# Edge-sum and attention loops written out, one weighing instruction and one one-hot instruction per attention batch

**Profile.** One profiled execution on the slowest core, in us unless ns is written; L12 is line 12 of the kernel. 1 busy time (PEld: TensorE's weight loads), 2 busy tenths in 40 slices (PEclk: granted clock), 3 DMA queues, 4 the chain that ended last, 5 costly groups with the idle time before them and its releaser, 6 DMA issues.

```text
span 13041.7 us, 161763 instructions
## 1 busy us (share of the span) xinstructions
PE 6390.7 (49%) x36085; PEld 5468.9 (42%) x36086; DVE 5818.9 (45%) x16151; ACT 1935.1 (15%) x4835; POOL 8453.6 (65%) x8396
## 2 busy tenths in 40 slices
PE   0189721455555569994444444344344443444443
PEld 0188621244444447774333333333333333333333
DVE  8444400123333341125555555555555555555555
ACT  0188300044444420000000000000000000000000
POOL 1777777377777720004777777577777757777776
PEclk8555765766666669996555555555555555555555
DMA  8143421222222217762222222222222222222222
GB/s 268 24 96 96 128 70 40 60 53 53 53 53 53 53 28 232 243 213 75 62 62 62 62 62 62 52 63 62 63 62 63 63 54 61 63 62 63 62 63 55
DMA packets 1052791, 1035.16 MB, mean 79 GB/s; under 512 B 641834, under 2 KB 758358, under 8 KB 1052336
## 3 DMA queue, kind: packets, MB, share of 16 engines
q1 hardware_dynamic: 704544, 611.05, 15.8%
q0 software_dynamic: 264160, 337.47, 12.6%
q10 hardware_dynamic: 83664, 82.78, 1.9%
HBM read 935.74 MB, written 96.55 MB: 79 GB/s over the span
## 4 chain that ended last, share of the span: by engine, by line
POOL 63%; issue 21%; PE 9%; DVE 3%; ACTq 2%; DMA 1%; POOLq 0%; DVEq 0%; ACT 0%; SPq 0%; PEldq 0%
POOL sb_HG L571 50%; POOL edge_counts L635 12%; PE sums L977 3%; ACTq L660 2%; PE psA L977 1%; PE psB L977 1%; PE psC L977 1%; PE psD L977 1%; PE psA L857 1%; PE psD L891 0%; PE psD L867 0%; DVE sb_ACC L1969 0%; PE psC L867 0%; DMA edge_counts<-sb_LW 0%; PE psB L883 0%
## 5 line engine op out<-in xcount | busy, mean ns | idle before, releaser
L571 POOL DMA_INDIRECT sb_HG<-attention_table,sb_NOW x4992 | 5207.1, 1043 | 1571.7 <-issue 1520.4
L909 PE MATMUL sums<-sb_HG 128*128 128x100 f32 x9984 | 2105.7, 403 | 485.7 <-DVE sb_HG L1946 462.4
L909 PEld LDWEIGHTS sums<-sb_HG 128*128 128x128 f32 x9984 | 2039.7, 314 | 512.5 <-issue 499.6
L635 POOL DMA_INDIRECT edge_counts<-sb_HG x1625 | 1629.8, 1003 | 765.1 <-issue 495.2
L571 POOL DMA_INDIRECT sb_HG<-feature_table,sb_NOW x1612 | 1521.2, 944 | 556.4 <-issue 491.0
L1969 DVE TENSOR_TENSOR sb_ACC<-sb_ACC,sums 128x100 f32 x4992 | 1273.4, 255 | 1075.1 <-PE sums L909 378.4
L919 PEld LDWEIGHTS sums<-sb_HG 128*128 128x128 f32 x6656 | 1303.7, 295 | 372.0 <-issue 371.9
L919 PE MATMUL sums<-sb_HG 128*128 x6656 | 1320.8, 380 | 199.4 <-DVE sb_ACC L1502 120.6
L1502 DVE TENSOR_TENSOR sb_ACC<-sb_ACC,sums 128x97 f32 (+1 forms) x3328 | 849.4, 255 | 678.3 <-DVE sb_ACC L1502 156.3
L774 ACT ACTIVATE psC<-sb_SB 128x128 f32<-128x128 f32 x156 | 43.8, 281 | 6680.5 <-DVE sb_SB L1922 6680.5
L1094 PE MATMUL psD<-sb_ident,sb_SB 128*128 128x128 f32 x156 | 74.0, 475 | 1889.9 <-DVE sb_SB L1850 1889.9
(11 more groups left out here) (445 smaller groups left out, 9457.4 us busy)
## 6 DMA issues: line engine op xcount, KB each, us to landing
sb_HG<-edge_counts SPq DMA_DIRECT2D x1152, 256.0 KB, 3.4
sb_H<-rel_rows SPq DMA_DIRECT2D x312, 512.0 KB, 3.8
sb_HG<-attention_table,sb_NOW POOLq DMA_INDIRECT x4992
sb_HG<-in_edge_attr_dram SPq DMA_DIRECT2D x201, 384.0 KB
edge_counts<-sb_LW ACTq DMA_DIRECT2D x12, 6272.0 KB, 42.5
edge_counts<-sb_HG POOLq DMA_INDIRECT x1625
sb_HG<-feature_table,sb_NOW POOLq DMA_INDIRECT x1612, 2.5
sb_EA<-in_edge_attr_dram SPq DMA_DIRECT2D x201, 128.0 KB
```

What stands on the lines that cost most here:

```text
L571: pool.indirect_dma_start(to, None, rows, bass.IndirectOffsetOnAxis(ap=index, axis=0)).then_inc(landed, 16)
L635: pool.indirect_dma_start(every_count, bass.IndirectOffsetOnAxis(ap=slot_of[:, f:f + 1], axis=0), tally[:, f:f + 1], None).then_inc(scatte ...
L909: last = nc.tensor.matmul(bank[:, k // 4, k % 4 * width:(k % 4 + 1) * width], HOT[:, hot, k, :], G[:, slot, k, 0:width], start=True, stop= ...
```

**Timings so far.**

| what | before |
|---|---|
| time, median of 3 runs | 13044.44 us (13031.49 to 13044.54) |
| time of the profiled execution | 13043.55 us |
| its span | 13041.7 us |
| granted TensorE clock, mean | 0.626 |
| busy: POOL / PE / PEld / DVE / ACT | 65% / 49% / 42% / 45% / 15% |
| chain that ended last | POOL 63%, issue 21%, PE 9%, DVE 3%, ACT's queue 2% |
| of it: gathers (L571) / scatter of counts (L635) | 50% / 12% |
| POOL gathers of the second layer (L571, feature_table) | 1612, mean 944 ns, 1521.2 us |
| the three attention layers | about 5982 to 8325, 8400 to 10672 and 10760 to 13019 us |

**Computes.**

```python
h = (x @ W).reshape(N, H, C)
alpha_s = jnp.einsum('nhc,hc->nh', h, a_src)
alpha_d = jnp.einsum('nhc,hc->nh', h, a_dst)
e = jax.nn.leaky_relu(alpha_s[src] + alpha_d[dst], NEG_SLOPE)
m = jax.ops.segment_max(e, dst, num_segments=N)
ex = jnp.exp(e - m[dst])
den = jax.ops.segment_sum(ex, dst, num_segments=N)
alpha = ex / (den[dst] + 1e-16)
msg = h[src] * alpha[:, :, None]
out = jax.ops.segment_sum(msg, dst, num_segments=N)
...
m = h[src] + edge_attr                                   # first layer
aggr = jax.ops.segment_sum(m, dst, num_segments=N_NODES)
...
msg = jax.nn.relu(x[src] + edge_attr @ We + be)          # second layer
aggr = jax.ops.segment_sum(msg, dst, num_segments=x.shape[0])
```

**Patch.** The loops over groups in the first two layers (SyncE's loads, GpSimd's gathers, ScalarE, TensorE, VectorE) and those over pairs of batches in attention become Python loops, so that each engine has every step as an instruction of its own with constant semaphore values. In attention, `weigh` takes the four groups of a batch in one instruction and counts `rows_ready` once. `hot_next(0)` builds the one-hots of all four groups in one instruction, and `hot_next(2)` is gone.

```diff
-                with pool.Fori(0, ROUNDS1) as it:
-                    for slot in range(RING1):
-                        rows(RING1 * it + slot, 2 * it + slot // SIX, slot, U)
-                for g in range(RING1 * ROUNDS1, LOADS):
+                for g in range(LOADS):
                     rows(g, g // SIX, g % RING1, U if g < LOADS - 1 else LAST_LOAD)
 
             def attention_rows(t):
 
-                with pool.Fori(0, BATCHES // 2) as it:
+                for it in range(BATCHES // 2):
...
-            with act.Fori(0, ROUNDS) as it:
-                for j in range(UN):
-                    hot_of(Stage("L0"), j % 2, UN * U * it + U * j, UN * it + j, 2)
+            for g in range(GROUPS):
+                hot_of(Stage("L0"), g % 2, U * g, g, 2)
...
-                        if n % 2 == 0:
-                            pe.wait_ge(SEM["rows_ready"], 4 * it + (t2.base["rows_ready"] + n // 2 + 1))
+                        if n % BG == 0:
+                            pe.wait_ge(SEM["rows_ready"], 2 * it + (t2.base["rows_ready"] + n // BG + 1))
                         segment_group(t2, it, 8, n, n, n, WT)
...
-                with pe.Fori(0, BATCHES // 2 - 1) as it:
+                for it in range(BATCHES // 2):
                     batch(it, 0)
-                    batch(it, 1)
-                batch(BATCHES // 2 - 1, 0)
-                batch(BATCHES // 2 - 1, 1, more=False)
+                    batch(it, 1, more=it < BATCHES // 2 - 1)
...
-            with dve.Fori(0, ROUNDS) as it:
-                for j in range(UN):
-                    add_up(t0, UN * it + j, j % 2, D + 1)
+            for g in range(GROUPS):
+                add_up(t0, g, g % 2, D + 1)
...
                 def hot(it, n):
 
-                    hots(n % 8, 8 * U * it + U * n, 2).then_inc(SEM["hot_built"], 2)
+                    hots(n % 8, 8 * U * it + U * n, BG).then_inc(SEM["hot_built"], BG)
...
                     ask_lane(v.tensor_scalar(diag[:, 0:P], ident[:, :], scan[:, 0:1], None, ALU.mult))
                     adds(4)
-                    hot_next(2)
                     reply()
...
                 def weigh(slot):
-                    rows = G[:, slot:slot + 2, :, 0:D].rearrange("p s k (h c) -> p (s k) h c", h=HEADS)
-                    w = psC[:, 0:P].rearrange("p (t h) -> p t h", h=HEADS)[:, slot % BG * U:(slot % BG + 2) * U, :]
-                    v.tensor_tensor(rows, rows, w.unsqueeze(3).broadcast_to([P, 2 * U, HEADS, C]), ALU.mult)\
+                    rows = G[:, slot:slot + BG, :, 0:D].rearrange("p s k (h c) -> p (s k) h c", h=HEADS)
+                    w = psC[:, 0:P].rearrange("p (t h) -> p t h", h=HEADS)
+                    v.tensor_tensor(rows, rows, w.unsqueeze(3).broadcast_to([P, BT, HEADS, C]), ALU.mult)\
                      .then_inc(SEM["rows_ready"], 1)
...
                     weigh(BG * half)
-                    weigh(BG * half + 2)
-                    adds(1)
                     if more:
                         turned(it, BG * (half + 1))
                         turned(it, BG * (half + 1) + 1)
-                    adds(7)
+                    adds(8)
...
-                with dve.Fori(0, BATCHES // 2 - 1) as it:
-                    batch(it, 0)
-                    batch(it, 1)
-                batch(BATCHES // 2 - 1, 0, last=True)
-                batch(BATCHES // 2 - 1, 1, more=False, last=True)
+                for it in range(BATCHES // 2):
+                    last = it == BATCHES // 2 - 1
+                    batch(it, 0, last=last)
+                    batch(it, 1, more=not last, last=last)
```

More of the change, by code:

```diff
@@ L299, in gnn_kernel @@
             "chase": chase,
-            "attend": segment | {"idx_ready": BATCHES, "rows_ready": GROUPS // 2, "lane_step": LANE_STEPS * BATCHES,
+            "attend": segment | {"idx_ready": BATCHES, "rows_ready": BATCHES, "lane_step": LANE_STEPS * BATCHES,
                                  "lane_ask": LANE_ASKS * BATCHES, "lane_reply": LANE_ASKS * BATCHES,
@@ L444, in load_attrs @@
                 load(1, 1)
[L445 to L450, removed]
+                for g in range(2, LOADS - 1):
+                    emptied(g)
+                    load(g, g % 2)
                 emptied(LOADS - 1)
@@ L464, in load_tiles @@
                 whole = (LOADS - 1) // RING0
[L465 to L468, removed]
+                for g in range(LOADS - 1):
                     load(g, g % RING0)
@@ L511, in load_rows @@
                 sp.wait_ge(rel_ready, 3 + l)
-                with sp.Fori(0, GROUPS // 4) as it:
+                for it in range(GROUPS // 4):
                     for j in range(2):
@@ L778, in exps @@
                     nc.scalar.activation(lone[0:1, 4:8], lone[0:1, 4:8], ACT.Exp).then_inc(SEM["exp_made"], 1)
-                with act.Fori(0, BATCHES // 2) as it:
+                for it in range(BATCHES // 2):
                     exps(0, it)
@@ L1051, in _ @@
             attr_product(0, t.base["attr_in0"] + 16, 1, 0)
-            whole = (LOADS - 2) // UN
-            with pe.Fori(0, whole) as it:
-                for j in range(UN):
-                    turn(UN * it + j, j % 2, UN // 2 * it + ((j + 1) // 2 + 1))
-            for g in range(UN * whole, GROUPS):
+            for g in range(GROUPS):
                 turn(g, g % 2, (g + 1) // 2 + (2 if g + 1 == LOADS - 1 else 1), g + 1 < LOADS, g < LOADS)
@@ L1680, in _ @@
             add_product(0, 0, 0, 0)
[L1681 to L1689, removed]
+            for g in range(GROUPS):
                 if g + 1 < LOADS:
                     add_product(g + 1, (g + 1) // SIX, (g + 1) % SIX, (g + 1) % RING1)
+                if g % SIX == SIX - 2 and g // SIX + 2 < 2 * ROUNDS1 + 2:
+                    sources(g // SIX + 2, g // SIX % 2)
                 add_up(t1, g, g % 2, D)
```

**Outcome.** New time over old: 1.0016, so close to no change.

The changed kernel takes 13064.44 us (median of 34 runs, 13049.19 to 13077.06); the kernel before takes 13044.34 us beside it (34 runs). The ratio is 1.0016, with a 95% interval of 1.0011 to 1.0022: slower by 20 us. The forecast was 13150 us, in a range from 13060 to 13230.

The account below looks back on a forecast made before the run. The prediction took attention to be bound by GpSimd's gathers. The merged one-hots would add 128 us and written-out code take back some 20 us, giving about 13150 us, with a range of 13060 to 13230.

Parts of the forecast that it names:

- the second term: Attention's one-hots: written-out code may let them start a little earlier against the gathers and take back some 20 us.
- GpSimd's gathers bound attention: Attention: 4992 gathers of 1043 ns set the time; what VectorE and TensorE save falls into slack.
- Writing out the loops gives GpSimd nothing: GpSimd's loops: straight-code scatter has the same 0.30 us of issue per instruction as looped gathers, so no gain.
- two instructions get two discounts and one gets one: Attention's one-hots: each instruction grants one discount of about 0.6 to 0.9 us; merging two removes one.
- The merged one-hots start at the place of the first: Attention: one gather lengthened by 3.85 us instead of 3.03 per batch, 0.8 us in 156 batches, 128 us.
- The first term: Attention: merging two one-hot instructions costs 0.8 us in each of 156 batches, 128 us.
- The way to the other side: Attention: blocked gather 1.1 us after one-hots, excess 3.2 us; stage starts and ends save 60 us: about 13010 us; faster 0.09.
- the rule: Attention: a blocked gather's excess is the one-hot's duration less the gather's later start, less 0.12 us.

**Why the prediction was right in direction and wrong in size.**

The outcome is the difference of two effects of more than 100 us, and the prediction saw only one at its size. GpSimd's gathers set the pace of attention, and a gather that starts while VectorE builds one-hots is held up until they are done. Taken one after another, the parts of the change measured so: with VectorE's attention loop alone written out the kernel took 12923.2 us, 126 less than before; with all other loops written out too, and the weighing in one instruction, 12929.9; and with the one-hots of a batch in one instruction instead of two, which is the whole change, 13064.4, some 135 more. What is left is 20 us, slower than the 13044.3 of before.

The forecast had 128 us for the merged one-hots and gave 20 back for the written-out loops: 13150 us, in a range from 13060 to 13230. That the sign came out as forecast, and the time 4 us inside the range, is in part luck: with the second term at its real size only 20 us were left between slower and faster.

- **GpSimd's gathers bound attention, and work saved on VectorE and TensorE falls into slack.** The first half was right: the gathers' idle time is the same after (1519.4 us against 1520.4), and with almost all one-hots left out the kernel took 12602.9 us. The second half was right for work, not for its place in time: VectorE sets where among the gathers its one-hots fall.
- **Writing out the loops gives GpSimd nothing.** Right for GpSimd's own code: 0.30 us between gathers in either form. As a statement on the whole change it was wrong.
- **A gather that starts during a one-hot instruction ends 0.82 us after it, so two instructions get two discounts and one gets one.** Right, in all seven kernels that were timed with one-hots: every held-up gather ended 0.81 to 0.82 us after the instruction. With the instruction's duration and the offset (from its start to that of the held-up gather) measured, the duration less the offset less 0.12 us gives the mean excess of the gather over its usual 0.944 us to 0.01 us (before 1.50 and 1.49; after 3.25 and 3.24). The estimate of 4.45 us for the merged instruction met 4.42.
- **The merged one-hots start at the place of the first, with the gather 0.48 us behind, and written-out code takes back some 20 us.** This is the step that failed, in the size of its second term, the 20 us. Written-out code took back 85 us: with the one-hots merged and all loops kept the kernel took 13149.5 us, and the changed kernel 13064.4. With VectorE's loop alone put back into the changed kernel it took 112 us more, and where the one-hots are two instructions, so that two gathers gain, writing that loop out gave 126. The first part holds only while VectorE keeps its loop: merged in the loop, the mean offset was 0.51 us and the excess 3.78 us, for a forecast of 3.85. In written-out code the one-hots start 1.41 us after the head of the batch instead of 1.82 (medians), and the offset is 1.05 us. The excess is 0.54 us less in each of 153 batches, 83 us. The first term was near: for 128 us the merge measured 106 in the loops and 135 in written-out code.
- **The way to the other side, with the gather 1.1 us behind and an excess of 3.2 us, for 13010 us.** That offset and excess are what happened (1.05 and 3.24). The price beside it was wrong: it counted another 60 us from the starts and ends of stages, and there was no such gain. The first gather of attention started at 6033 us before and 6041 after, and from the last gather of a layer to the first of the next it took 104 us before and 108 after. About half of these 4 us comes with the single weighing and half with the single one-hot instruction: it took 106 us in the kernel that was written out and weighed at once but built its one-hots in two instructions, and 106 in the one with the merge alone.

The two profiled executions differ by 39.5 us, and their traces account for that: the long gathers' excess grew from 457 to 496 us (+39), that of gathers between 1.0 and 1.5 us, which meet short VectorE instructions, fell from 34 to 10 (-24), the other gathers of attention took 6 us more in all, the stretches between and after the layers' gathers grew by 10, and attention started 8 us later. The medians differ by 20 only. Which of these parts is smaller in a usual execution isn't shown: plain gathers took 2 ns more in this execution than in that of before (945.7 against 943.5 ns), about 10 us in all, and the start of attention lies anywhere between 6021 and 6048 us in the profiled executions, with loops or without.

That the shift comes from VectorE's own loop, and no other engine's, is shown from both sides: putting that loop back into the changed kernel took it from 13064.4 to 13176.4 us, and writing it out in the kernel before, with every other loop kept, took that from 13049.4 to 12923.2. That a later start is enough is shown by one more addition ahead of the one-hots, with the same work in all: 13125.4 us. What in the loop costs the 0.4 us was not isolated. Most of it is idle time of VectorE ahead of the first additions, which is 0.66 us in a loop and 0.30 us in written-out code (medians).

The Trainium skill, in "SBUF — State Buffer", section "Who interferes with whom", says that a VectorE instruction with two inputs in SBUF contends with a GpSimd instruction that reads SBUF, and that one with at most one such input, outside the modes that use two ports, does not contend with GpSimd. The trace agrees: the one-hot comparison reads two tensors of SBUF and holds up the gather, which reads its indices there, until 0.82 us after its end; the weighing, of 3.35 us, has one input in PSUM, and the 448 gathers that started beside it in the changed kernel took 0.95 us on average.

**What to carry to other kernels.**

When the engine that sets the pace is held up by another engine's instructions, count for each the duration less the time by which the held-up instruction starts behind it. Splitting such an instruction gains that discount once more, and merging two loses it once. Then ask of every other edit, even one on an engine with slack, how far it moves the start of those instructions against the busy engine's rhythm: here an earlier start by 0.4 us was worth about as much as the merge (126 us against 106 and 135). Try the parts of such a change one by one, since here one part alone was 126 us faster than the kernel before and the whole 20 us slower.

**What the runs showed of the hardware that was not expected.**

- A gather that starts first is not held up. A gather that had started 0.21 us ahead of the one-hots kept its 0.94 us (9004.35 against 9004.56 in the changed kernel), and the next ran until 0.82 us past their end. Even a start at the same moment, or nearly, is enough: in nine batches of the changed kernel the gather started between 2 ns ahead of the one-hots and 8 ns behind and took 0.94 or 0.95 us, while the one-hot instruction took 4.45 to 4.47 us instead of 4.42. One of them:

```profile
9091.02 0.95 POOL L565 DMA_INDIRECT sb_HG<-attention_table,sb_NOW  x1 [0.31 <-issue]
9091.02 4.46 DVE L1467 TENSOR_TENSOR sb_HG<-sb_iota_row,sb_REL 128x4096 f32<-128x4096 f32 x1
9092.27 4.02 POOL L565 DMA_INDIRECT sb_HG<-attention_table,sb_NOW  x1 [0.30 <-issue]
```

- The 0.12 us of the rule are the gather's own 0.94 us less the 0.82 us that it needs after the one-hots' end. What the gather does in them isn't shown.
- The offset is much the same in most batches though nothing synchronizes the two engines at that point: the head starts when the last gather lands, which ties it to GpSimd's rhythm of 1.25 us. In the changed kernel the blocked gather came 0.90 to 1.26 us after the one-hots in 145 of 153 cases.
- Written-out code made VectorE reach the one-hots 0.41 us sooner (1.41 us against 1.82), and none of GpSimd's own instructions sooner.
